# Stores of y on ScalarE's queue, loads of x on SyncE's

## What was changed

The twenty store issues move from SyncE's program into ScalarE's. The store of the first half of sequence b - 1 is issued after ScalarE has copied the rows of sequence b, that of the second half after the exponentials of b and ahead of the copy of M for b. The last sequence's stores are issued at the end. SyncE issues the loads of sequences 4 to 7 one after the other, each when the store of its half has landed. The waits of each store and load are the same as before.

```diff
@@ -31,7 +31,6 @@
     LAST = NB - 1
     SLOTS = 4
     RING = 8
-    LAG = 1
     OJ = 4
     PAIRS = 3
     BW = C * R + R
@@ -164,13 +163,6 @@
                     sp.wait_ge(stored[b % SLOTS][h], 16 * PIECES[b - SLOTS])
                 sp.dma_start(chunks(b, h * HC, HC), half_in_dram(x, b, h)).then_inc(x_in[b % SLOTS][h], 16)
 
-            def store(b, h):
-                cs = HC // PIECES[b]
-                for i in range(PIECES[b]):
-                    sp.wait_ge(y_added, (b * C + h * HC + (i + 1) * cs) // 2)
-                    sp.dma_start(half_in_dram(y, b, h, i * cs, (i + 1) * cs),
-                                 chunks(b, h * HC + i * cs, cs)).then_inc(stored[b % SLOTS][h], 16)
-
             def load_up(i):
                 ks = slice(i * KE // 2, (i + 1) * KE // 2)
                 sp.dma_start(up_sb[:, ks, :].rearrange("p k m -> p (k m)"),
@@ -198,11 +190,8 @@
             for n, b, h in ((4, 2, 0), (6, 2, 1), (5, 3, 0), (7, 3, 1)):
                 sp.wait_ge(w_used, (n + 1) * WN)
                 load_x(b, h)
-            for n in range(NB * XH):
-                store(n // XH, n % XH)
-                later = n - LAG + SLOTS * XH
-                if n >= LAG and later < NB * XH:
-                    load_x(later // XH, later % XH)
+            for n in range(SLOTS * XH, NB * XH):
+                load_x(n // XH, n % XH)
             for i in range(SLOTS):
                 for h in range(XH):
                     sp.wait_ge(stored[i][h], 16 * (PIECES[i] + PIECES[i + SLOTS]))
@@ -380,6 +369,13 @@
 
         @block.scalar
         def _(act):
+            def store(b, h):
+                cs = HC // PIECES[b]
+                for i in range(PIECES[b]):
+                    act.wait_ge(y_added, (b * C + h * HC + (i + 1) * cs) // 2)
+                    act.dma_start(half_in_dram(y, b, h, i * cs, (i + 1) * cs),
+                                 chunks(b, h * HC + i * cs, cs)).then_inc(stored[b % SLOTS][h], 16)
+
             def quarters(b):
                 act.wait_ge(bx_mm, b + 1)
                 nc.scalar.copy(xq[:, :], bx_ps[:, :]).then_inc(xq_done, 1)
@@ -418,8 +414,12 @@
             for b in range(1, NB):
                 quarters(b)
                 x_rows(b)
+                store(b - 1, 0)
                 exponentials(b)
+                store(b - 1, 1)
                 copy_m(b)
+            store(LAST, 0)
+            store(LAST, 1)
 
         @block.vector
         def _(dve):
```

## The program it belongs to

```python
c    = (x @ B[ids].T) @ A[ids].T                  # rank 16
base = c @ W_org.T
coef = softmax((mean(c, axis=1) @ Wq.T) @ keys.T / sqrt(128))
delta = sum_e coef[:, e] * (c @ lora_down[e]) @ lora_up[e]
y = x + base + delta                              # (8, 512, 2048) f32
```

## Baseline

| what | value |
|---|---|
| time, median of 3 runs | 230.66 us (230.62 to 231.36) |
| the profiled execution, time / span | 230.82 us / 229.0 us |
| TensorE busy | 204.7 us, 89% of the span |
| VectorE busy | 83.5 us, 36% |
| ScalarE busy | 24.8 us, 11% |
| bytes moved | 95.65 MB, mean 418 GB/s over the span |
| HBM read / written | 61.95 MB / 33.55 MB |
| TensorE's mean granted clock | 0.934 of full speed |

### Its profile

The page is one execution under the profiler, slowest core; times in us unless marked ns, Lnnn a source line. Parts: engine busy times, 40 slices in busy tenths (PEclk is TensorE's granted clock), DMA queues, the critical chain, the costliest instruction groups (busy, mean ns, idle before and its releaser), DMA issues.

```text
span 229.0 us, 2489 instructions
## 1 busy us (share of the span) xinstructions
PE 204.7 (89%) x1088; PEld 70.7 (31%) x1088; DVE 83.5 (36%) x105; ACT 24.8 (11%) x62; POOL 3.0 (1%) x12
## 2 busy tenths in 40 slices
PE   7699999999999999999999999988299879997910
PEld 3255554333444233232232322322012212232300
DVE  1000000000100000288494975935641933594930
ACT  2000110001200000220221202212101200221000
POOL 0000040000000000000000000000000000000000
PEclk9999999999999999999999999999859967999555
DMA  6999999999999999999999999999999999999995
GB/s 237 429 429 436 425 434 418 446 424 426 432 424 424 432 424 426 432 421 425 422 435 412 429 422 435 424 424 429 434 424 418 446 418 438 426 424 441 414 429 222
DMA packets 7498, 95.65 MB, mean 418 GB/s; under 512 B 832, under 2 KB 832, under 8 KB 832
## 3 DMA queue, kind: packets, MB, share of 16 engines
q1 hardware_dynamic: 7488, 95.51, 98.5%
HBM read 61.95 MB, written 33.55 MB: 417 GB/s over the span
## 4 chain that ended last, share of the span: by engine, by line
PE 57%; DMA 33%; DVE 5%; SPq 0%; issue 0%; ACT 0%
PE y_ps L226 25%; DMA out_y<-xs 23%; PE bx_ps L262 7%; PE y_ps L308 7%; PE m_ps L293 7%; DMA xs<-in_x 6%; PE y_ps L218 6%; DVE xs L448 5%; DMA xs<-in_w_gq 3%; PE m_ps L284 2%; PE y_ps L219 2%; PE bx_ps L269 1%; PE y_ps L238 0%; PE m_ps L275 0%; SPq L165 0%
## 5 line engine op out<-in xcount | busy, mean ns | idle before, releaser
L448 DVE TENSOR_TENSOR xs<-y_ps,xs 128x1024 f32<-128x1024 f32 x64 | 75.0, 1218 | 45.4 <-PE y_ps L308 45.3
L226 PE MATMUL y_ps<-xs,head_sb 128*128 128x512 f32 x128 | 57.6, 599 | 0.0
L308 PE MATMUL y_ps<-xr,m_sb 16*128 16x512 f32 x256 | 45.7, 704 | 1.2 <-ACT m_sb L401 0.7
L262 PE MATMUL bx_ps<-xs,b_sb 128*32 128x512 f32 x256 | 33.6, 623 | 8.8 <-DMA xs<-in_x 8.8
L226 PEld LDWEIGHTS y_ps<-xs,head_sb 128*128 128x128 f32 x128 | 23.5, 190 | 31.0 <-issue 30.9
L293 PE MATMUL m_ps<-up_sb,g_scaled 128*16 128x512 f32 x256 | 30.6, 610 | 0.0
L308 PEld LDWEIGHTS y_ps<-xr,m_sb 16*128 16x128 f32 x256 | 14.5, 198 | 30.7 <-DVE xs L448 12.4
L218 PE MATMUL y_ps<-xs,head_sb 128*128 128x512 f32 x32 | 16.5, 596 | 2.2 <-DMA xs<-in_w_gq 2.2
L262 PEld LDWEIGHTS bx_ps<-xs,b_sb 128*32 128x32 f32 x256 | 6.8, 110 | 26.4 <-issue 23.9
L293 PEld LDWEIGHTS m_ps<-up_sb,g_scaled 128*16 128x16 f32 x256 | 6.9, 100 | 23.3 <-issue 20.2
L471 DVE COPY p_sb<-y_ps 128x512 f32<-128x512 f32 x2 | 1.4, 692 | 30.2 <-PE y_ps L226 30.2
(11 more groups left out here) (33 smaller groups left out, 37.6 us busy)
## 6 DMA issues: line engine op xcount, KB each, us to landing
xs<-in_x SPq DMA_DIRECT2D x16, 2048.0 KB, 15.7
out_y<-xs SPq DMA_DIRECT2D x12, 2048.0 KB, 19.1
xs<-in_w_main SPq DMA_DIRECT2D x8, 2048.0 KB, 19.9
out_y<-xs SPq DMA_DIRECT2D x8, 1024.0 KB, 10.4
xs<-in_w_gq SPq DMA_DIRECT2D x4, 1280.0 KB, 11.8
up_sb<-in_up SPq DMA_DIRECT2D x2, 2048.0 KB, 25.1
head_sb<-in_head SPq DMA_DIRECT2D x1, 1104.5 KB, 5.3
xs<-in_b_tab SPq DMA_DIRECT2D x1, 1024.0 KB, 16.4
```

What stands on the lines that cost most here:

```text
L226: mm = nc.tensor.matmul(y_ps[:, j * S:(j + 1) * S], a_sb[:, n, :], w_ring[:, at, j * S:(j + 1) * S], start=(n == 0), stop=(n == C - 1))
L262: mm = nc.tensor.matmul(bx_ps[at:at + TILE, :], b_sb[:, b, c * R:c * R + TILE], chunks(b, c), start=(c < 4), stop=(c >= C - 4))
L308: mm = nc.tensor.matmul(y_ps[:, bank * S:(bank + 1) * S], m_sb[rows, b % 2, i * P:(i + 1) * P], xr[rows, b % 2, :], start=True, stop=True)
L448: nc.vector.tensor_tensor(at, y_ps[:, pair:pair + 2 * S], at, ALU.add).then_inc(y_added, 1)
```

## Expected

The prediction took transfers, not an engine, to bound the kernel where the change acts. Transfers 0, tail 0 and ordering noise within half a microsecond gave 230.5 us, range 228.8 to 233.0.

## On the chip

The edit hardly moved the run time (-0.26%).

The changed kernel takes 230.47 us (median), the kernel before 231.09 us in the same comparison (16 runs of each). The ratio is 0.9974, with a 95% interval of 0.9961 to 0.9986: a gain of 0.6 us. A run in which the chip was in a slower state (here one of the changed kernel, at 236.66 us, and further down two at 236.5 us) is left out of its ratio. The profiled execution after took 230.60 us, its span is 228.8 us.

The account below looks back on a forecast made before the run.

Parts of the forecast that it names:

- The wait that was taken from the stores is worth 0 us: SyncE's loads wait 62.1 us for earlier stores' landings; with a full queue meanwhile, removing that order was claimed worth 0 us.
- Transfers gain 0 us: Where loads and stores share the queue: same bytes at 430 GB/s, no more bytes per microsecond, so 0 us.
- no change: Whole kernel: time within 0.3% of the kernel before, given a chance of 0.56.
- Finished stores go out earlier: Stores of y: issued once VectorE has added and ScalarE gets there, so earlier issue and more transfers outstanding, for 0 us.
- The last loads land about where they do now: End of the loads: two evenly sharing queues keep one store per load; the load before last stays near 184.68 us.
- The last compute has 4.7 us of slack: Kernel's end: the last compute, ending at 219.66 us, may slip about 4.7 us before it shows; tail term 0.
- The way to the slower side: Store queue takes over half, last loads land 9.8 us later, compute tail becomes the end: 235.8 us; slower had 0.22.

## Looking back

### Why the prediction was right, and which step missed

The time barely moved because the transfers fill the DMA engines before and after, with the same bytes. While loads and stores run together (110 to 208 us), the share is 1.01 in both kernels and the rate 427 and 428 GB/s. That the bytes set the end of the kernel before was shown by leaving out 1 MB of one store, on which no load depends: it took 2.7 us off (ratio 0.9882, 0.9852 to 0.9912), where 1.05 MB at 428 GB/s is 2.4 us. The forecast of 230.5 us met the measured 230.47 us, but that closeness is in part luck: the forecast started from 230.66 us and so meant 0.2 us less, while the kernel before took 231.09 us beside the changed one, and 0.6 us went.

- **The wait that was taken from the stores is worth 0 us: nearly right.** SyncE stood 62.1 us waiting for landed stores, with a full queue behind it. After the change it stands 82.0 us, and the kernel is no slower. The Trainium skill's page "DMA: Bandwidth & Descriptors", section "Issuing engines are not separate DMA queues", says that transfers started by several engines run on the same 16 engines and that this saves only the time to initiate them; the equal 427 and 428 GB/s agree.
- **Transfers gain 0 us: missed by a little.** The measured 0.6 us (ratio 0.9974, 0.9961 to 0.9986) shows in the transfers. At the landing of the store of sequence 5's first half (2 MB), all loads and the same stores are done in both kernels: that is 204.1 us before and 203.4 us after, though 0.3 us of this stood already at 105 us, before any store had landed. In a kernel with ScalarE's queue only for the stores of the first four sequences, and the remaining stores on SyncE, it came at 203.1 us, and the ratio was 0.9978 (0.9967 to 0.999). So the gain needs only the first four sequences' stores on the second queue, and is not made after the last load. It lies under the 0.3% within which the forecast had set "no change".
- **Finished stores go out earlier: only some.** Of the sixteen half sequences, five (sequence 2's second half to sequence 4's second half) were issued 1.8 to 7.3 us earlier. The other eleven were issued 2.5 to 5.1 us later, in part because TensorE's granted clock was 0.94 instead of 1.00 at 6 to 60 us of this execution, where both kernels do the same, and the first y came 2.8 us later.
- **The last loads land about where they do now: wrong.** The load before the last, from which the chain to the last compute starts, landed at 188.5 us instead of 184.7 us, and the last load at 198.2 us instead of 194.4 us. The forecast let two queues share evenly, one store per load. From the third of the eight late loads on this holds: they land 9.7 to 10.4 us apart after the change, 9.7 to 10.2 us before. But that third load already landed 3.5 us late (148.8 against 145.3 us), so more stores had gone ahead of it. Not all of this need be the change's. In an execution of the changed kernel with the clock at 1.00 from 6 to 60 us, and 1 MB left out of a store that lands later, the load before the last landed at 187.0 us, 2.3 us late instead of 3.8 us. With the stores of the last four sequences put back in their places on SyncE's queue, the last load was issued at 181.1 us, as after the change (181.2 us), and landed 4.9 us earlier, at 193.3 us; 4.9 us is what one 2 MB store takes at 428 GB/s. So stores that go ahead of the last loads delay them.
- **The last compute has 4.7 us of slack: near enough, with two errors that nearly cancel, and it decided the outcome.** The forecast took the queue to be full until 226.8 us, where its own row (4 us times 0.34, from 225 us) gives 226.4 us, and gave the last 1 MB piece 2.4 us. The last piece in fact landed at 228.55 us before the change, and on a short queue it takes 4.6 to 4.8 us from its issue. By these numbers the last compute, at 219.66 us, had about 4.1 us. After the change it ended 3.8 us later, at 223.5 us, and the time did not rise: the last piece of y found a short queue and landed 4.8 us after its issue instead of 8.9 us. On one queue, with each load placed one store later, the last compute ended 8.0 us later and the kernel took 234.52 us, 3.3 us more (1.0141, 1.0111 to 1.0172), so about 4 to 5 us were swallowed; that run also moved only 373 GB/s at 110 to 130 us, so it does not fix the slack to a tenth.
- **The way to the slower side did begin.** The forecast named it: stores take more than their half, loads come late, and the compute tail becomes the end. It went 3.8 us of the way and used up nearly all of the slack. With the same 1 MB left out of the changed kernel only about 0.8 us came off it (0.994, 0.9914 to 0.9966, against 0.9974), and the share fell to 0.14 at 214 to 216 us while the last piece waited for its compute. Yet with 2.6 us of TensorE's work taken from the last sequence the time stayed at 0.9973: transfers and compute tail now end together.

What stays open is why two queues gain those 0.6 us. Each transfer lands in 16 parts. The first part of that store of sequence 5 lands at nearly the same time in both kernels, 200.9 us before and 200.8 us after; the last parts make the difference. The 16 parts are 3.2 to 4.1 us apart in the three traces with one queue, and 2.2 to 2.7 us in the five in which the first four sequences' stores had a queue of their own. Whether this spread is the cause, or the earlier issue of some stores, was not settled. A run that kept two queues but held the stores to the old pace gave 0.9994 (0.9972 to 1.0016), which includes both a full gain and none; its store of sequence 5's first half did land as early as after the change, at 203.1 us.

### What to carry to other kernels

A long wait on an issuing engine was worth nothing here, with a full queue behind it: read the DMA share of the stretch, not the wait. Moving transfers to a second queue changes who shares with whom, so ask when the last load lands and how much slack the compute behind it has; here 3.8 us of lateness vanished in about 4 us of slack, while 8.0 us of it, on one queue with the loads one store later, went with a loss of 3.3 us. Leaving out some bytes on which nothing depends is a quick test of whether transfers set the end. Before two traces are compared, the granted clock of a stretch that the change doesn't touch tells how far their times are shifted anyway.

### What the runs showed that was not expected

The transfers of one queue do not stop at once. In the kernel before the share falls over some 3 us:

```profile
224.00:225.00 1.00, 0.00 (x0) 0.00 (x0) 0.00 (x0) 0.00 (x0) 0.00 (x0) 0.50 0.97 410
225.00:226.00 1.00, 0.00 (x0) 0.00 (x0) 0.00 (x0) 0.00 (x0) 0.00 (x0) 0.50 0.68 287
226.00:227.00 1.00, 0.00 (x0) 0.00 (x0) 0.00 (x0) 0.00 (x0) 0.00 (x0) 0.50 0.47 197
227.00:228.00 1.00, 0.00 (x0) 0.00 (x0) 0.00 (x0) 0.00 (x0) 0.00 (x0) 0.50 0.19 82
```

In the changed kernel, whose queue had run short at 210 to 218 us, it stays up and breaks off:

```profile
226.50:227.00 0.50, 0.00 (x0) 0.00 (x0) 0.00 (x0) 0.00 (x0) 0.00 (x0) 0.50 0.90 377
227.00:227.50 0.50, 0.00 (x0) 0.00 (x0) 0.00 (x0) 0.00 (x0) 0.00 (x0) 0.50 0.97 410
227.50:228.00 0.50, 0.00 (x0) 0.00 (x0) 0.00 (x0) 0.00 (x0) 0.00 (x0) 0.50 0.06 17
```

Each transfer reports 16 landings. Of the last transfer, the first and the last of them are 3.0 us apart in the kernel before and 0.45 us in the changed one; with less work for TensorE in the changed kernel, where the queue did not run short, they are 2.5 us apart. The Trainium skill's page "DMA: Bandwidth & Descriptors", in "Why a DMA increments its semaphore by 16 and not by 1", says that the engines of one transfer finish independently; the spread of 3.0 us agrees. In the gap the mean share was 0.90 for 10 us, 1.0 us of idle time. But from 208.4 us to the end the last landings of each 2 MB follow one another by 5.1, 5.0, 5.0 and 4.9 us, where the kernel before has 4.9 us each time: the latest part lost only 0.4 us. So most of the idle time seems to fall on engines that were ahead; which engine is the latest was not measured.
